# Carried sums of a sorted edge list: one store behind the output in place of thirteen indirect scatters

**Profile.** How to read it: one execution, slowest core, us unless ns; L and a number is a source line. 1 busy time by engine, 2 the same in 40 slices (tenths; PEclk the granted TensorE clock), 3 DMA queues, 4 the chain that set the end, 5 groups by cost and what they waited for, 6 DMA issues and landing times. The chain is left out here.

```text
span 16121.7 us, 259900 instructions
## 1 busy us (share of the span) xinstructions
PE 8240.4 (51%) x75452; PEld 7447.2 (46%) x75452; DVE 6705.2 (42%) x24185; ACT 5671.5 (35%) x13374; POOL 11290.4 (70%) x11862
## 2 busy tenths in 40 slices
PE   6555551566554753444432443441444444788886
PEld 4545541555554643333322333331444443777775
DVE  5555553777775863333344333334222224111112
ACT  2555551777774531222211222220211111333331
POOL 4777767677775457777767777767777773777773
PEclk9777765877887975666665666665555555999996
DMA  4444441322223743444432444432322221444441
GB/s 154 161 161 161 161 137 56 98 93 93 90 92 137 257 135 103 147 146 145 145 106 86 146 145 145 145 125 58 85 84 84 84 82 53 142 145 145 145 146 51
DMA packets 887810, 1965.20 MB, mean 122 GB/s; under 512 B 384390, under 2 KB 463440, under 8 KB 846481
## 3 DMA queue, kind: packets, MB, share of 16 engines
q1 hardware_dynamic: 418593, 797.27, 14.4%
q0 software_dynamic: 361120, 582.27, 14.3%
q10 hardware_dynamic: 107776, 582.40, 9.4%
HBM read 1095.90 MB, written 894.54 MB: 123 GB/s over the span
## 5 line engine op out<-in xcount | busy, mean ns | idle before, releaser
L112 POOL DMA_INDIRECT eg_got<-gat_table,eg_rows x4992 | 4726.6, 947 | 1541.5 <-issue 1494.8
L112 POOL DMA_INDIRECT e_got<-table,e_rows x3328 | 3159.5, 949 | 1029.9 <-issue 1004.0
L1321 PE MATMUL eg_ps_sum<-eg_got,eg_equal 128*128 128x136 f32 (+1 forms) x9984 | 2076.7, 383 | 274.1 <-DVE eg_got L1409 252.4
L1328 ACT ACTIVATE eg_outs<-eg_ps_sum 128x544 f32<-128x544 f32 (+1 forms) x1248 | 676.1, 542 | 4282.9 <-PE eg_ps_sum L1321 4270.6
L1321 PEld LDWEIGHTS eg_ps_sum<-eg_got,eg_equal 128*128 128x128 f32 x9984 | 1971.5, 292 | 337.5 <-ACT eg_outs L1328 182.8
L117 POOL DMA_INDIRECT sorted_rows<-sort_rows,sort_dest x1664 | 1621.2, 974 | 533.3 <-issue 499.2
L1353 PE MATMUL eg_small<-ident,eg_score 128*128 128x128 f32 (+1 forms) x312 | 138.6, 444 | 3176.0 <-DVE eg_score L1392 3176.0
L1353 PEld LDWEIGHTS eg_small<-ident,eg_score 128*128 128x128 f32 (+1 forms) x312 | 47.1, 151 | 3203.4 <-DVE eg_score L1392 3203.4
L1390 DVE TENSOR_TENSOR eg_diff<-eg_small,eg_got 128x128 f32<-128x128 f32 (+1 forms) x312 | 79.1, 254 | 2736.3 <-DMA eg_got<-gat_table,eg_rows 2736.3
L1587 DVE TENSOR_SCALAR e_got<-e_ps_second 128x512 f32<-128x512 f32 x416 | 287.8, 692 | 1828.8 <-PE e_ps_second L1570 1807.4
L567 PE MATMUL e_ps_sum<-e_got,e_equal 128*128 128x64 f32 x3328 | 630.2, 353 | 677.9 <-DMA e_got<-table,e_rows 677.9
(11 more groups left out here) (524 smaller groups left out, 21304.8 us busy)
## 6 DMA issues: line engine op xcount, KB each, us to landing
gat_out<-eg_outs ACTq DMA_DIRECT2D x208, 1152.0 KB
eg_equal_b<-equal_d SPq DMA_DIRECT2D x312, 512.0 KB
out<-e_outs ACTq DMA_DIRECT2D x208, 512.0 KB
out<-e_outs ACTq DMA_DIRECT2D x104, 1024.0 KB
values<-e_zeros_b SPq DMA_DIRECT2D x104, 768.0 KB
values_q<-e_zeros_b SPq DMA_DIRECT2D x104, 768.0 KB
sort_value<-values_q SPq DMA_DIRECT2D x104, 768.0 KB
e_value<-values SPq DMA_DIRECT2D x104, 768.0 KB
```

Of the source, the lines that this page charges most:

```text
L112: return e.indirect_dma_start(out, None, table, bass.IndirectOffsetOnAxis(ap=index, axis=0), **kw)
L1321: last_i = e.matmul(ps_sum[q % 2][:, i, 0:FG], equal[q % 4][:, i, :], got[k][:, t, :], start=True, stop=True)
L1328: e.activation(outs[k % 2][:, tiles, 0:FG], ps_sum[q % 2][:, :, 0:FG], ACT.Copy).then_inc(copied.sem, 1)
```

**Old kernel.**

| what | value |
|---|---|
| median of three runs | 16102.5 us (16097.51 to 16102.52) |
| span of the profiled execution | 16121.7 us |
| the profiled execution's own time | the page gives its span alone |
| POOL busy | 11290.4 us (70%) |
| PE busy | 8240.4 us (51%) |
| DVE busy | 6705.2 us (42%) |
| ACT busy | 5671.5 us (35%) |
| indirect gathers of the GAT passes, POOL | 4992 of them, mean 947 ns |

**Reference program.**

```python
h = relu(layernorm(x));  x = x + layer0(h, ...)   # segment_sum(h[src] * attn[src], dst)
h = relu(layernorm(x));  x = x + layer1(h, ...)   # segment_sum(relu([x[row], x[col]] @ W.T + b), row)
h = relu(layernorm(x));  x = x + layer2(h, ...)   # three GAT layers: segment softmax and sum over dst
h = relu(layernorm(x));  x = x + layer3(h, ...)   # segment_sum(mlp([x[sender], edge_attr]), receiver)
```

**Modification.** The output of a pass gets 1,664 more rows. `finish_sums` stores `patch` there with one plain DMA, row 13 q + b for tile 128 b + q. When the first pass makes its tables, `end_row` of a node whose first and last edge lie in different tiles points to the row of its last tile in that block. The scatters, the gathers of spans and the class `PatchRows`, which worked out where to scatter, go; so do the tables that fed them.

```diff
 def by_group(table):
-    return table.rearrange("(g p t) c -> g p t c", p=P, t=GT)
+    return table[0:EP].rearrange("(g p t) c -> g p t c", p=P, t=GT)
...
 # first_pass, sync
             for s in B2:
-                e.dma_start(self.span[s].rearrange("(h l) a -> h l a", l=P), span[0:NT, s, :, :]).then_inc(tables_out, 16)
                 e.dma_start(by_node(cnt_tab[s, :]), cnt[0:NT, s, :]).then_inc(tables_out, 16)
...
 # first_pass, vector
-            e.tensor_copy(span[:, :, :, 0], pos[:, 0]).then_inc(ve, 1)
-            e.tensor_copy(span[:, :, :, 1], pos[:, 1]).then_inc(ve, 1)
             e.tensor_scalar(empty[:, :, :], cnt[:, :, :], 0.0, float(SKIP), ALU.is_equal, ALU.mult).then_inc(ve, 1)
-            e.wait_ge(ve, c(4))
+            e.wait_ge(ve, c(2))
+            e.tensor_scalar(tile_i[:, :, :, :], pos_i[:, :, :, :], 7, None, ALU.logical_shift_right).then_inc(ve, 1)
+            e.wait_ge(ve, c(1))
+            e.tensor_copy(tile_f[:, :, :, :], tile_i[:, :, :, :]).then_inc(ve, 1)
+            e.tensor_scalar(split_i[:, 0], tile_i[:, 1], P - 1, None, ALU.bitwise_and).then_inc(ve, 1)
+            e.tensor_scalar(split_i[:, 1], tile_i[:, 1], 7, None, ALU.logical_shift_right).then_inc(ve, 1)
+            e.wait_ge(ve, c(3))
+            e.tensor_tensor(crosses[:, :, :], tile_f[:, 0], tile_f[:, 1], ALU.not_equal).then_inc(ve, 1)
+            e.tensor_copy(split_f[:, :, :, :], split_i[:, :, :, :]).then_inc(ve, 1)
+            e.wait_ge(ve, c(2))
+            e.scalar_tensor_tensor(split_f[:, 0], split_f[:, 0], float(TB), split_f[:, 1], ALU.mult, ALU.add).then_inc(ve, 1)
+            e.wait_ge(ve, c(1))
             row_numbers(e, ve, c, node_rows[:, :, :, :], pos_i[:, :, :, :], tmp[:, :, :, :])
             e.tensor_copy(row_f[:, :, :, :], node_rows[:, :, :, :]).then_inc(ve, 1)
             e.tensor_scalar(aligned[:, :, :], pos_i[:, 0], P - 1, None, ALU.bitwise_and).then_inc(ve, 1)
             e.wait_ge(ve, c(2))
+            e.scalar_tensor_tensor(split_f[:, 0], split_f[:, 0], float(EP), row_f[:, 1], ALU.add, ALU.subtract).then_inc(ve, 1)
+            e.wait_ge(ve, c(1))
+            e.tensor_tensor(split_f[:, 0], split_f[:, 0], crosses[:, :, :], ALU.mult).then_inc(ve, 1)
+            e.wait_ge(ve, c(1))
+            e.tensor_tensor(row_f[:, 1], row_f[:, 1], split_f[:, 0], ALU.add).then_inc(ve, 1)
+            e.wait_ge(ve, c(1))
...
 # finish_sums
-            patch_rows = PatchRows(self, ph, s) if name in ("f0", "f1") else None
...
         def sync(e):
             e.dma_start(rows[:, :, :], last[1].rearrange("(b q) c -> q b c", q=P)).then_inc(loaded, 16)
             e.dma_start(patch[:, :, :], last[0].rearrange("(b q) c -> q b c", q=P)).then_inc(patch_in, 16)
+            e.wait_ge(patched, 1)
+            e.dma_start(out[EP:EP + T].rearrange("(q b) c -> q b c", b=TB), patch[:, :, :]).then_inc(patch_out, 16)
+            e.wait_ge(patch_out, 16)
 
         def gpsimd(e):
-            if not heads and patch_rows:
-                patch_rows.gpsimd(e)
...
-            e.wait_ge(patched, 1)
-            for b in range(TB):
-                scatter(e, out[:, :], self.patch_row[:, s, b:b + 1], patch[:, b, :], EP - 1).then_inc(patch_out, 16)
-            e.wait_ge(patch_out, TB * 16)
...
-                if patch_rows:
-                    patch_rows.vector_keys(e)
...
-                if patch_rows:
-                    patch_rows.vector(e)
...
 # all passes: the output grows
-        out = self.dram("out0", (EP, D))
+        out = self.dram("out0", (EP + T, D))
...
 # Collect
-                gather(e, self.to[:, t, :], self.out[:, :], self.end_row[:, t:t + 1], EP - 1).then_inc(self.rows_in[j], 16)
+                gather(e, self.to[:, t, :], self.out[:, :], self.end_row[:, t:t + 1], EP + T - 1).then_inc(self.rows_in[j], 16)
...
 # TileKeys: only the last key of each tile is loaded, spread and compared; first_key goes
```

More of the change, by code:

```diff
@@ L190, in constants @@
         self.count = self.sb("count", [P, 2, NT])
-        self.first_key = [self.sb(f"first_key{s}", [P, TB], dt) for s, dt in enumerate((I32, F32))]
-        self.patch_row = self.sb("patch_row", [P, 2, TB], I32)
         self.group_key = self.sb("group_key", [NG, 2, GT], I32)
@@ L350, in first_pass @@
         pos_i = ph.sb("pos_i", [P, 2, 2, P], I32)
-        span = ph.sb("span", [P, 2, P, 2], I32)
+        tile_i = ph.sb("tile_i", [P, 2, 2, P], I32)
+        tile_f = ph.sb("tile_f", [P, 2, 2, P])
+        split_i = ph.sb("split_i", [P, 2, 2, P], I32)
+        split_f = ph.sb("split_f", [P, 2, 2, P])
+        crosses = ph.sb("crosses", [P, 2, P])
         node_rows = ph.sb("node_rows", [P, 2, 2, P], I32)
@@ L361, in first_pass @@
         group_in = ph.sem("group_in")
-        self.span = [self.dram(f"span{s}", (NP, 2), I32) for s in B2]
         row_tab = self.dram("row_tab", (2, 2, NP), I32)
@@ L397, in sync @@
                     e.dma_start(by_node(row_tab[a, s, :]), node_rows[0:NT, a, s, :]).then_inc(tables_out, 16)
-            e.wait_ge(tables_out, 8 * 16)
+            e.wait_ge(tables_out, 6 * 16)
             for s in B2:
@@ L1696, in sync @@
             e.dma_start(patch[:, :, :], last[0].rearrange("(b q) c -> q b c", q=P)).then_inc(patch_in, 16)
+            e.wait_ge(patched, 1)
+            e.dma_start(out[EP:EP + T].rearrange("(q b) c -> q b c", b=TB), patch[:, :, :]).then_inc(patch_out, 16)
+            e.wait_ge(patch_out, 16)
         def gpsimd(e):
-            if not heads and patch_rows:
-                patch_rows.gpsimd(e)
[L1701 to L1709, removed]
-            e.wait_ge(patched, 1)
-            for b in range(TB):
-                scatter(e, out[:, :], self.patch_row[:, s, b:b + 1], patch[:, b, :], EP - 1).then_inc(patch_out, 16)
-            e.wait_ge(patch_out, TB * 16)
+            c = Count()
+            e.memset(pick[:, :], 1.0).then_inc(picked, 1)
+            e.wait_ge(picked, c(1))
+            e.affine_select(out=pick[:, :], in_=pick[:, :], compare_op=ALU.is_ge, fill=0.0, base=0,
+                            pattern=[[1, HF]], channel_multiplier=-ch).then_inc(picked, 1)
+            e.wait_ge(picked, c(1))
+            e.affine_select(out=pick[:, :], in_=pick[:, :], compare_op=ALU.is_ge, fill=0.0, base=ch - 1,
+                            pattern=[[-1, HF]], channel_multiplier=ch).then_inc(picked, 1)
         def tensor(e):
@@ L1822, in vector @@
             e.sem_inc(patched, 1)
-        ph.run(sync=sync, gpsimd=gpsimd, tensor=tensor, vector=vector, scalar=scalar)
+        ph.run(sync=sync, gpsimd=gpsimd if heads else None, tensor=tensor, vector=vector, scalar=scalar)
     def block0(self):
@@ L2115, in block1 @@
         values = self.values1
-        out, last = self.dram("out1", (EP, D)), self.dram("last1", (2, T, D))
+        out, last = self.dram("out1", (EP + T, D)), self.dram("last1", (2, T, D))
         self.carried_pass(values, out, last)
@@ L2175, in gat_layer @@
         FG, FO = HF + heads, HF + 2 * heads
-        out, last = self.dram(f"gat_out{n}", (EP, FO)), self.dram(f"gat_last{n}", (2, T, FO))
+        out, last = self.dram(f"gat_out{n}", (EP + T, FO)), self.dram(f"gat_last{n}", (2, T, FO))
         self.gat_pass(f"eg{n}", table, out, last, self.values2, heads, ch)
@@ L2359, in block23 @@
         ph.run(sync=sync, gpsimd=close.collect.gpsimd, tensor=tensor, vector=vector, scalar=scalar)
-        out, last = self.dram("out3", (EP, H)), self.dram("last3", (2, T, H))
+        out, last = self.dram("out3", (EP + T, H)), self.dram("last3", (2, T, H))
         self.attr_pass("e3", table, out, last, (w_attr, w_mid, b_rows, one_rows))
@@ L2832, in __init__ @@
     def __init__(self, kn, ph, s, table, dt):
-        self.first_key, self.to, self.table, self.ints = kn.first_key[s], kn.links[:, s, :], table, dt is I32
-        self.by_tile, self.last = ph.sb("key_by_tile", [NG, 2, GT], dt), ph.sb("key_last", [P, T], dt)
+        self.to, self.table, self.ints = kn.links[:, s, :], table, dt is I32
+        self.by_tile, self.last = ph.sb("key_by_tile", [NG, GT], dt), ph.sb("key_last", [P, T], dt)
         self.last_f = ph.sb("key_last_f", [P, T]) if self.ints else self.last
-        self.keys = kn.dram(f"tile_key{s}", (2, T), dt)
+        self.keys = kn.dram(f"tile_key{s}", (1, T), dt)
         self.keys_in, self.keys_out, self.keys_spread, self.keys_float = (
@@ L2840, in load @@
     def load(self, e):
[L2841 to L2848, removed]
+        e.dma_start(self.by_tile[:, :], self.table[:, P - 1, :, 0]).then_inc(self.keys_in, 16)
+        e.wait_ge(self.keys_in, 16)
+        e.dma_start(self.keys[0, :].rearrange("(g t) -> g t", t=GT), self.by_tile[:, :]).then_inc(self.keys_out, 16)
+        e.wait_ge(self.keys_out, 16)
+        e.dma_start(self.last[:, :], self.keys[0:1, :].to_broadcast([P, T])).then_inc(self.keys_spread, 16)
     def links(self, e):
-        e.wait_ge(self.keys_spread, 2 * 16)
+        e.wait_ge(self.keys_spread, 16)
         if self.ints:
@@ L2856, in links @@
```

**Forecast.** Serial chains at six joints bound the gain: f0 and f1 about 25 us each, first two fg 12 each, third and f3 about 13 each, 100 us, less 3 for tables; 16102.5 - 97 is 16005.5, taken as 16008, range 15985 to 16040.

**Effect.** Run time went down by 0.73%.

The changed kernel takes 15982.52 us (median of four runs, 15979.61 to 15982.93) against 16101.9 us before (median of four as well; the forecast started from the 16102.5 us of the first three): a ratio of 0.9927, 95% interval [0.9914, 0.994], or 119.4 us less. The page of the profiled execution after the change has

The account below looks back on a forecast made before the run.

Parts of the forecast that it names:

- what leaves this chain leaves the end of the run: At the six joints between pass and collection nothing runs beside the serial chain, so its savings, 100 us, shorten the kernel.
- The wait of the adds for the gathers of spans: At f0 and f1 the adds into the patch wait behind thirteen gathers; removing this saves about 10 us each.
- The added table work: On the serial table chain ahead of f0: some ten vector instructions, less two casts and two DMA issues, add 3 us once.
- the price of the store with its barrier: At the joints: 6.4 us from the fg load plus about 2 for the barrier; at f0 6.5 us with barrier.
- scatters against store: At the joints one store replaces scatters and barrier, saving 15 us at f0, about 12 at the first fg joint.
- The strongest way to the other side: Grown, shifted outputs and the dense block slow long gather passes by 1%, some 140 us: about 16150 us; chance of slower 0.02.

**Why the prediction was right in its mechanism and short in its size.**

The main cause: between a pass and its collection the kernel ran one serial chain with nothing else beside it, and 123 us of that work went. Thirteen scatters and their landing stood at the end of each of the six joints of this kind, about 21 us from the last add to the next phase; one store takes 3.3 to 5.1 us. With the thirteen scatters put back alone, into the same dense block, that part of the six joints grew by 99.7 us and the kernel took 16092.29 us on a chip where the kernel before took 16112.67, so only 20.4 us of the gain were left.

Point by point:

- That what leaves this chain leaves the end of the run was right. The six joints lost 125.8 us in the traces, the table chain grew by 2.8, and the timed gain is 119.4.
- The wait of the adds for the gathers of spans, about 10 us each at f0 and f1, was sized well: 10.8 and 10.4. With only these gathers and what feeds them put back, unused, the two phases grew by 20.9 us and the kernel took 16014.52 us, where the kernel before took 16112.67.
- The added table work, forecast at 3 us, measured 3.56 less 0.79, so 2.8.
- The step that failed is the price of the store with its barrier. It was taken from the load of a block of the same size at the start of the first fg phase, 6.4 us from issue to use, with 2 us added for the barrier by estimate: 8.4 at the first two fg joints, 6.5 by estimate at f0 and f1. It measured 4.74 and 5.10, and 3.35 and 3.33. So scatters against store was forecast at 80 us in sum (15 + 15 + 12 + 12 + 13 + 13) and measured 102.2. These 22 us are most of the miss of 25.5 us (16008 forecast, 15982.5 measured); another 2.5 us were given away when a sum of 16005.5 was raised to 16008.

Why that load was a poor price for the store is known in part. It was not alone: the phase issues a second load of the same size 0.45 us later. The view of the DMA engines of the kernel before, over 8285 to 8300 us, shows both:

```profile
GB/s 0 0 63 121 132 226 273 312 355 356 349 307 306 303 295 295 298 295 295 293 177 35 20 6 0 0 0 0 0 0 0 0 0 0 0 0 0 0 0 0
DMA packets 3360, 1.92 MB, mean 128 GB/s; under 512 B 32, under 2 KB 3360, under 8 KB 3360
```

1.92 MB pass in some 7 us, at about 300 GB/s for most of it and in runs of 576 bytes, while by the same view of the changed kernel the store moves its 0.96 MB in 2.4 us, with one long run for each partition. When the block was stored in the order of the tiles, so with the same short runs, the store took 1 us more at this joint and 7.3 over all six. That is what the run shows, and it is 1 of the 3.7 us by which the store was priced too high here: alone, this store of short runs took 5.63 us from issue to the next phase with the barrier, less than the 6.4 us that the load took without one. That the rest of the gap comes from the second load in flight, and from a completion that was counted once in the load and again in the barrier, is argued and was not run by itself. After the last byte of the store (8265.6) only 1.5 us pass until the next phase's first issue, completion and barrier together; no run shows the 2 us that the forecast gave to the barrier.

The Trainium skill would have priced it better. In "DMA: Bandwidth & Descriptors", section "Anatomy of one DMA — SWDGE (gpsimd) path", a DMA is given a fixed part of about 2.0 us, most of it the wait for the written bytes' receipt, and a part of its bytes over 436 GB/s; for 958,464 bytes that gives 4.2 us by estimate, for 425,984 bytes 3.0. The page fits it on another issuing path than this store's; still the trace comes near it, with 4.66 and 3.26 us from issue to the next phase at the first fg joint and at f0, and 0.3 to 0.9 us above the estimate over the six joints, the barrier included. The same page of the Trainium skill says in its section "Why small descriptors are slow (HBM only)" that short runs lose to a fixed overhead for each packet; the trace agrees in direction, with 296 GB/s for runs of 576 bytes against about 400.

The strongest way to the other side, that grown outputs or the dense block would slow the passes and collections by 1%, did not come about. The kernel before with its outputs grown alone took 16113.25 us against 16112.67, and the median gather of the collections went from 1000 to 997 ns, as did, from 947 to 944, that of the GAT passes, which the change leaves as they were.

**What to carry to other kernels.**

Where indirect scatters only put computed rows where a later gather will look for them, leave the rows in a dense block with one plain store, and point the gather's table at it: here thirteen scatters cost 1.29 us each in series plus 3 to 4 us of landing and barrier, and the store 3.3 to 5.1 us in all. Price a store in a serial joint from its bytes alone in flight plus one completion, not from a load that has a second one behind it (what that second one costs was argued here, not run), and look at the run length in memory. A phase that only fixes up carried values is worth a look at its own timeline even where it holds 2% of the span, since nothing else runs beside it.

**What was not expected.**

A scatter costs the same for all row lengths and destinations here: 0.98 us on POOL with 0.30 before it, for rows of 256 bytes at f0 and of 576 at fg, spread over the output or dense. On POOL it is paid by the instruction; only what follows the last scatter differed, by some 1 us at f0 and f1.

With the block stored in the order of the tiles, in runs of one row, the third fg joint, whose rows are 264 bytes long, lost far more than the others: last add to next phase rose from 3.95 to 6.53 us, where f0 with rows of 256 bytes rose from 3.35 to 4.27. The timeline and the DMA engines of that run, over 13275.8 to 13282.8 us:

```profile
13275.92 0.38 SPq L1712 DMA_DIRECT2D gat_out<-fg_patch  x1
13282.36 0.53 SPq L2277 DMA_DIRECT2D g3c_w_p<-in_L_gnn_Wp  x1
```

```profile
GB/s 0 0 0 0 0 3 184 237 226 226 223 225 223 226 219 222 167 94 33 2 0 0 0 0 0 0 0 0 0 0 0 0 0 0 0 0 0 0 0 0
DMA packets 1680, 0.44 MB, mean 63 GB/s; under 512 B 1680, under 2 KB 1680, under 8 KB 1680
```

The bytes have passed by about 13279.2 (slices of 0.175 us), and yet 3.2 us go by until the next phase; in the same kernel it is 1.2 us at f0 and at f3 and 1.4 at the first fg joint. What is waited for there stays open.

One gather of the thirteen, the seventh, took 3.95 us at f0 before the change and 3.96 with the gathers put back, where the others take 0.95; it is some 3 of the 10.8 us. It is the one gather that starts while DVE runs the scan over the tiles (2409.36 to 2412.98 in the view of the kernel with the gathers back, where the gather runs from 2409.77 to 2413.73). In all six f0 and f1 phases that have these gathers it ends 0.75 or 0.76 us after the scan, whether it takes 3.98 or 3.47 us. So it seems to wait for the scan; no run moved the scan, so that stays a reading of the traces.
